# Two small-head attentions: projections and attention in one block, with the parts of q and k stored batch by batch

## What was changed

The block of the projections is gone. A class `Projections` gives each engine its part, and `small_head_attention` runs these parts at the head of its own block, with its own PSUM banks. ScalarE writes `hi` and VectorE `lo`, straight from PSUM in layer 0; in layer 2 VectorE multiplies from PSUM and `full` has two slots. The fill of `q_stack` moves from VectorE to GpSimd, ahead of the other two fills, and SyncE waits for all three. Batch 0 is stored in two portions, heads 0 to 3 first; batches 1, 2 and 3 are stored in steps -1, 0 and 1, between the loads of groups. Cut diff (`end` and the new semaphores' names are left out):

```diff
-def small_head_projections(nc, g, stacks, hd, wq, wk, wv, wq_swapped=None, wk_swapped=None):
...
+class Projections:
+    def __init__(self, nc, g, hd, wq, wk, wv, wq_swapped, wk_swapped):
+        self.nc, self.s, self.g, self.hd = nc, g.s, g, hd
+        self.rope = wq_swapped is not None
+        self.heads = P // hd
+        self.parts = self.heads // 16
+        self.per_b = [wq, wq_swapped, wk, wk_swapped] if self.rope else [wq, wk]
+        self.wv = wv
+        self.taken = self.s["taken" if self.rope else "split"]
+        self.q_scr, self.k_scr = (g.scratch[n].rearrange("(b e r) t -> b e r t", b=B, e=self.heads) for n in "qk")
+    def buffers(self):
+        g = self.g
+        return (g.sb("full", [P, 2, 2, T], F32), g.sb("hi", [P, 2, N], F32), g.sb("lo", [P, 2, N], F32),
+                g.sb("rope", [P, 2, T], F32))
+    def use(self, full, hi, lo, rope_t, banks):
+        self.full, self.hi, self.lo, self.rope_t, self.banks = full, hi, lo, rope_t, banks
+    def task(self, b, kind):
+        return b * (len(self.per_b) + 1) + kind
+    def bank(self, b, kind):
+        return self.banks[self.task(b, kind) % len(self.banks)]
+    def tensor(self, pe):
+        s, nc, g, n_form = self.s, self.nc, self.g, len(self.per_b)
+        def wait_taken(n):
+            b, kind = divmod(n, n_form + 1)
+            if kind == n_form:
+                pe.wait_ge(s["evac"].sem, s["evac"].at(b + 1))
+            else:
+                pe.wait_ge(self.taken.sem, self.taken.at(b * n_form + kind + 1))
+        pe.wait_ge(s["late"].sem, s["late"].at(LATE))
+        for b in range(B):
+            for kind, w in enumerate(self.per_b + [self.wv]):
+                n, bank = self.task(b, kind), self.bank(b, kind)
+                if n >= len(self.banks):
+                    wait_taken(n - len(self.banks))
+                if kind < n_form:
+                    mm = nc.tensor.matmul(bank, g.square(w), g.hT[:, cols(b)], start=True, stop=True)
+                else:
+                    for t in range(T // P):
+                        at = b * T + t * P
+                        mm = nc.tensor.matmul(bank[:, t * P:(t + 1) * P], g.hT[:, at:at + P], g.square(w),
+                                              start=True, stop=True)
+                mm.then_inc(s["mm"].sem, 1)
+        pe.wait_ge(s["evac"].sem, s["evac"].at(B))
+        pe.wait_ge(self.taken.sem, self.taken.at(B * n_form))
+    def scalar(self, act):
+        s, nc, g, parts = self.s, self.nc, self.g, self.parts
+        for b in range(B):
+            for i in range(2):
+                n = 2 * b + i
+                if self.rope:
+                    act.wait_ge(s["full"].sem, s["full"].at(n + 1))
+                    source = self.full[:, n % 2, 0]
+                else:
+                    act.wait_ge(s["mm"].sem, s["mm"].at(self.task(b, i) + 1))
+                    source = self.bank(b, i)
+                nc.scalar.activation(self.hi[:, i, cols(b)].bitcast(F32R), source, ACT.Copy).then_inc(s["hi"].sem, 1)
+            act.wait_ge(s["mm"].sem, s["mm"].at(self.task(b, len(self.per_b)) + 1))
+            nc.scalar.activation(
+                by_part(g.v_tok, parts)[:, b * parts:(b + 1) * parts],
+                self.bank(b, len(self.per_b)).rearrange("p (t i w) -> p i t w", t=T // P, i=parts), ACT.Copy
+            ).then_inc(s["evac"].sem, 1)
+    def vector(self, dve):
+        s, v, n_form = self.s, self.nc.vector, len(self.per_b)
+        def low(n):
+            b, i = n // 2, n % 2
+            dve.wait_ge(s["hi"].sem, s["hi"].at(n + 1))
+            source = self.full[:, n % 2, 0] if self.rope else self.bank(b, i)
+            v.tensor_tensor(self.lo[:, i, cols(b)], source, self.hi[:, i, cols(b)], ALU.subtract
+                            ).then_inc(s["split"].sem, 1)
+        def turn(n):
+            b, i = n // 2, n % 2
+            if n >= 2:
+                dve.wait_ge(s["split"].sem, s["split"].at(n - 1))
+            for form in range(2):
+                dve.wait_ge(s["mm"].sem, s["mm"].at(self.task(b, 2 * i + form) + 1))
+                v.tensor_tensor(self.full[:, n % 2, form], self.bank(b, 2 * i + form), self.rope_t[:, form], ALU.mult
+                                ).then_inc(s["taken"].sem, 1)
+            dve.wait_ge(s["taken"].sem, s["taken"].at(2 * n + 2))
+            v.tensor_tensor(self.full[:, n % 2, 0], self.full[:, n % 2, 0], self.full[:, n % 2, 1], ALU.add
+                            ).then_inc(s["full"].sem, 1)
+        if self.rope:
+            dve.wait_ge(s["dma"].sem, s["dma"].at(16))
+        for n in range(2 * B):
+            if self.rope:
+                turn(n)
+                if n:
+                    low(n - 1)
+            else:
+                low(n)
+        if self.rope:
+            low(2 * B - 1)
+    def store(self, sp, b, first, last, name):
+        s, hd = self.s, self.hd
+        for i, (scr, parts) in enumerate(((self.q_scr, (self.hi, self.hi, self.lo)),
+                                          (self.k_scr, (self.hi, self.lo, self.hi)))):
+            sp.wait_ge(s["split"].sem, s["split"].at(2 * b + i + 1))
+            for r, part in enumerate(parts):
+                sp.dma_start(scr[b, first:last, r * hd:(r + 1) * hd, :], part[first * hd:last * hd, i, cols(b)]
+                             ).then_inc(s[name].sem, 16)
+    STORED = 16 * 6
...
+def small_head_attention(nc, g, stacks, hd, scale, wq, wk, wv, wq_swapped=None, wk_swapped=None):
     s = g.s
+    differential = wq_swapped is not None
+    projections = Projections(nc, g, hd, wq, wk, wv, wq_swapped, wk_swapped)
+    full, hi, lo, rope = projections.buffers()
     heads = P // hd
     NG = B * heads // 4
     K1 = 3 * hd
...
     ST_BANKS = 3
     half = [slice(64 * h, 64 * h + 64) for h in range(2)]
     qs, ks, vg = stacks
-    with g.sb("probs", [P, KT, 4, T], F32) as probs, \
+    with full as full, hi as hi, lo as lo, rope as rope, \
+         g.sb("probs", [P, KT, 4, T], F32) as probs, \
          g.sb("neg_max", [P, 2, TILES], F32) as neg_max, \
          g.sb("max_parts", [TILES, 2, 2, P], F32) as max_parts, \
          g.sb("raw", [P, 2, T], F32) as raw, \
...
          g.pb("scoresT", [P, ST_BANKS, T], F32) as st_ps, \
          g.pb("values", [P, T], F32) as o_ps, \
          nc.Block() as block:
+        projections.use(full, hi, lo, rope, [sc_ps[:, n // 2, n % 2] for n in range(4)]
+                        + [st_ps[:, n] for n in range(ST_BANKS)] + [o_ps[:]])
         def group(i, p, d=0):
...
         @block.sync
         def _(sp):
+            def stored(name):
+                sp.wait_ge(s[name].sem, s[name].at(projections.STORED))
             def step(i, p):
+                now = i * BODY + p if isinstance(i, int) else None
+                if now == -3:
+                    projections.store(sp, 0, 0, 4, "store_first")
+                    projections.store(sp, 0, 4, heads, "store0")
+                    stored("store_first")
+                if now == -2:
+                    stored("store0")
+                if now == 1:
+                    stored("store1")
                 if at := group(i, p, 3):
                     gi, gp, n = at
...
                         for h in range(2):
                             own = dst[64 * h:64 * h + K1, gp]
                             sp.dma_start(own.bitcast(F32), src[h]).then_inc(s[f"load{gp}"].sem, 16)
+                if now in (-1, 0, 1):
+                    projections.store(sp, now + 2, 0, heads, f"store{now + 2}")
+                if now == 3:
+                    stored("store2")
+                    stored("store3")
                 if at := group(i, p, 1):
                     gi, gp, n = at
...
                                          max_parts[PAIRS * h:PAIRS * (h + 1), gp % 2, r]
                                          ).then_inc(s[f"rows{gp % 2}"].sem, 16)
+            if differential:
+                sp.dma_start(rope[:], g.dram["rope"]).then_inc(s["dma"].sem, 16)
+            sp.wait_ge(s["zeros"].sem, s["zeros"].at(3))
             steps(sp, step)
         @block.gpsimd
         def _(pool):
+            nc.gpsimd.memset(qs[:].bitcast(F32), 0.0).then_inc(s["zeros"].sem, 1)
+            nc.gpsimd.memset(ks[:].bitcast(F32), 1.0).then_inc(s["zeros"].sem, 1)
+            nc.gpsimd.memset(vg[:], 1.0).then_inc(s["zeros"].sem, 1)
+            pool.wait_ge(s["zeros"].sem, s["zeros"].at(3))
+            pool.wait_ge(s["evac"].sem, s["evac"].at(B))
             by_one = g.all_ones[:, 0:KT * WIDTH].rearrange("p (t j d) -> p t j d", t=KT, d=HD_V)
             minus_lam = g.neg_lam[:].unsqueeze(2).unsqueeze(3).broadcast_to([P, KT, 4 // PAIR, HD_V])
...
                         nc.scalar.activation(raw[:, gp % 2], o_ps[:], ACT.Identity,
                                              bias=g.den_eps(hd)).then_inc(s["raw"].sem, 1)
+            projections.scalar(act)
             steps(act, step)
         @block.vector
...
```

(36 more changed lines are left out.)

## The program it belongs to

```python
h = _layernorm(x, axis=-1) * (1 + ca) + sa
# layer 0
q, k, v = (h @ W.T for W in (Wq, Wk, Wv))        # 16 heads of 8
out = softmax(q @ k.T * 8 ** -0.5) @ v           # per head
# layer 2
q = _rope_interleaved((h @ Wq.T).reshape(b, t, 32, 4), cos, sin)
k = _rope_interleaved((h @ Wk.T).reshape(b, t, 32, 4), cos, sin)
attn1, attn2 = attend(q1, k1), attend(q2, k2)    # even and odd heads, shared v
a = attn1 - lam * attn2
```

## Baseline

| quantity | value |
| --- | --- |
| median of 3 runs | 2062.18 us (2061.71 to 2063.32) |
| the profiled execution: own time, span | 2064.4 us, 2062.6 us |
| TensorE (PE) busy | 1781.2 us, 86% |
| VectorE (DVE) busy | 1325.7 us, 64% |
| ScalarE (ACT) busy | 1175.8 us, 57% |
| GpSimd (POOL) busy | 395.1 us, 19% |
| mean granted TensorE clock | 0.923 of full speed |

### Its profile

The page is one execution under the profiler, slowest core; times in us unless marked ns, Lnnn a source line. Parts: engine busy times, 40 slices in busy tenths (PEclk is TensorE's granted clock), DMA queues, the critical chain, the costliest instruction groups (busy, mean ns, idle before and its releaser), DMA issues. The chain is left out here.

```text
span 2062.6 us, 31436 instructions
## 1 busy us (share of the span) xinstructions
PE 1781.2 (86%) x9938; PEld 1015.8 (49%) x9938; DVE 1325.7 (64%) x2205; ACT 1175.8 (57%) x2103; POOL 395.1 (19%) x396
## 2 busy tenths in 40 slices
PE   6499978999599999999889884999999868987897
PEld 3133346777266555565567741333333324635675
DVE  3588834666456656664467767888888635525676
ACT  3277767777255555555554451777777854254443
POOL 1000004343032223333133320000000000002333
PEclk8699988999699999999899995999999988897998
DMA  3311011210100000000021113000000000000320
GB/s 126 131 34 33 25 32 55 80 61 21 44 5 4 5 2 5 4 2 2 24 99 64 69 41 108 21 17 18 19 17 20 6 0 1 1 0 23 106 76 41
DMA packets 43402, 74.42 MB, mean 36 GB/s; under 512 B 9040, under 2 KB 25096, under 8 KB 39688
## 3 DMA queue, kind: packets, MB, share of 16 engines
q1 hardware_dynamic: 43296, 73.06, 10.8%
HBM read 58.13 MB, written 13.85 MB: 35 GB/s over the span
## 5 line engine op out<-in xcount | busy, mean ns | idle before, releaser
L547 ACT ACTIVATE probs<-scoresT 128x512 f32<-128x512 f32 x768 | 416.6, 595 | 193.6 <-PE scoresT L643 186.3
L571 DVE TENSOR_REDUCE neg_max<-scores 128x2 f32<-128x1024 f32 x384 | 459.6, 1223 | 98.3 <-PE scores L631 97.0
L1073 PE MATMUL up_ps<-h_parts,w_up_parts 128*128 128x512 f32 x1200 | 321.9, 422 | 40.2 <-POOL w_down_parts L1271 31.8
L1073 PEld LDWEIGHTS up_ps<-h_parts,w_up_parts 128*128 128x128 f32 x1200 | 243.0, 205 | 106.0 <-issue 39.6
L1209 DVE TENSOR_TENSOR hidden_parts<-hidden,hidden_parts 128x512 fp32r<-128x512 f32 x232 | 191.1, 844 | 79.4 <-ACT hidden_parts L1130 74.7
L643 PE MATMUL scoresT<-q_stack,k_stack 64*128 64x512 f32 x768 | 194.5, 503 | 39.4 <-ACT probs L547 38.3
L631 PE MATMUL scores<-k_stack,q_stack 62*128 62x512 f32 x768 | 167.4, 453 | 60.0 <-DMA k_stack<-scratch_k 39.2
L1081 PE MATMUL down_ps<-hidden_parts,w_down_parts 128*128 128x512 f32 x792 | 206.9, 404 | 4.4 <-DVE hidden_parts L1209 4.1
L654 PE MATMUL values<-probs,v_group 128*32 128x512 f32 x1536 | 206.4, 610 | 0.4 <-ACT probs L547 0.4
L643 PEld LDWEIGHTS scoresT<-q_stack,k_stack 64*128 64x128 f32 x768 | 72.8, 186 | 254.8 <-ACT probs L547 236.4
L1611 DVE CUSTOM_DVE_ANT_0 biased<-scores,alibi 128x128 bf16<-128x128 f32 (+3 forms) x256 | 114.7, 485 | 117.1 <-PE scores L1716 117.1
(11 more groups left out here) (243 smaller groups left out, 2521.8 us busy)
## 6 DMA issues: line engine op xcount, KB each, us to landing
weights_of<-scratch_comb SPq DMA_DIRECT2D x25, 1024.0 KB, 4.8
scratch_q<-hi SPq DMA_DIRECT2D x16, 256.0 KB
scratch_k<-hi SPq DMA_DIRECT2D x16, 256.0 KB
q_stack<-scratch_q SPq DMA_DIRECT2D x32, 96.0 KB
k_stack<-scratch_k SPq DMA_DIRECT2D x32, 96.0 KB
q_stack<-max_parts SPq DMA_DIRECT2D x192, 4.0 KB
q_stack<-scratch_q SPq DMA_DIRECT2D x64, 48.0 KB
k_stack<-scratch_k SPq DMA_DIRECT2D x64, 48.0 KB
```

The source lines that it names most:

```text
L547: nc.scalar.activation(probs[:, kt, j], st_ps[:, (TILES * gp + t) % ST_BANKS], ACT.Exp, scale=scale).then_inc(s["exp"].sem, 1)
L571: nc.vector.tensor_reduce(neg_max[:, gp % 2].rearrange("p (h c) -> p h c", h=2)[:, :, u], sc_ps[:, ring_slot(p, name)], X, ALU.max, negate ...
L1073: mm = nc.tensor.matmul(up_ps[:, n % 4], wup[:, q, w_part, k, t * P:(t + 1) * P], hp[:, h_part, cols(c)], start=w_part + h_part == 0, stop ...
```

## On the chip

The edit saved 1.2% of the run time.

The changed kernel takes 2038.33 us (median of 5 runs, 2034.53 to 2040.12), against 2062.18 us before (median of 5 runs, 2053.85 to 2063.46; the three runs of the table above are among them). The ratio is 0.9884, 95% interval 0.9862 to 0.9907: faster by 1.16%, about 24 us, with an interval of some 19 to 28 us. The profiled execution took 2035.45 us, its span is 2033.7 us.

The account below looks back on a forecast made before the run. Ahead of the scores, q and k stores then loads were taken to bound the first attention, VectorE's five passes per half the second. Gains of 10.5 + 12 - 1 = 21.5 us gave 2040.5 us, range 2034 to 2049.

Parts of the forecast that it names:

- its 12 us in the second attention: Second attention: VectorE's work ends at about 1248.5 and scores start there instead of at 1260.24, 12 us gained.
- First attention, forecast 10.5 us: First attention: fills, twelve store issues, then loads put first scores at about 60 instead of 70.64, 10.5 us earlier.
- fills 8.8 us: First attention: three fills in a row on GpSimd, 3.51 + 3.51 + 1.80 us, with no store before them, until 47.7.
- about 7 us: First attention: twelve store issues of at most 0.66 us each after the fills, ending at 54.7 to 55.6.
- 4 us and 1 us for the stores in flight: First attention: loads take 4.0 us as before, plus one microsecond for stores still in flight, before first scores.
- near 1226 in the old trace: Second attention: the table of rotations was estimated to land only near 1226, despite the fill and cast leaving VectorE.
- 22.5 us: Second attention: with the cast on ScalarE, VectorE's four passes leave 2.8 us of 3.25 per half, 22.5 in all.
- charged 1 us: Both attentions: three later stores run beside the first groups; maxima transfers may queue behind them, 1 us in all.
- strongest rival: Both attentions: each later set delays its group's maxima 5.4 us, 32 us lost, about 2072 us; chance of slower 0.04.
- 21.5 us forecast: Whole kernel: the summed gain, 10.5 + 12 - 1 = 21.5 us, giving 2040.5 us.

## Afterwards

### Why the prediction was right

The forecast was 2040.5 us, range 2034 to 2049; measured were 2038.33 us.

**The main cause.** The first group of each attention waits for the stores of batch 0 alone, and those of batches 1 to 3 run behind the first groups. Two kernels that differ in nothing else show it. With batch 0 in one portion and all four sets stored before the first load, the first score matmul came 34.54 us after the first fill in the first attention and 33.71 us in the second; with the later sets stored between the loads it came at 19.76 and 24.53 us. The overlap is worth 14.78 + 9.18 = 23.96 us. With the overlap alone taken out of the changed kernel it took 2067.67 us, 0.31% (0.16 to 0.46%) more than the kernel before. The forecast had this mechanism right: its 12 us in the second attention were 7.5 us of stores and loads hidden behind VectorE and 4.3 us from an earlier end of VectorE's work, and the runs gave 9.2 us for the overlap and 4.2 us for the rest, less 0.5 us for the division in two portions.

**The other parts nearly cancel.** The three fills in a row ahead of the stores cost the first attention: with the same 24 stores ahead of the loads it stood at 34.54 us where the kernel before had 31.76, 2.8 us lost, most of it because the first store goes 8.7 us after the first fill instead of 6.3. With SyncE waiting for the fills just before the loads, and no longer before the stores, the first scores came 17.38 us after the first fill instead of 22.80. The cheaper passes of VectorE and the merged block gain 37.90 - 33.71 = 4.2 us in the second. The division of batch 0 in two portions costs 3.0 and 0.5 us. Together: 23.96 - 2.78 + 4.19 - 3.52 = 21.85 us. This agrees with the two stretches by construction, since each term is a difference between two of the kernels; its worth is in the sizes of the terms, read from one execution each.

**First attention, forecast 10.5 us, measured 8.96.** The steps were right in kind: fills 8.8 us (8.73 measured), then twelve issues, then loads. The term mis-sized is that of the issues, "about 7 us", with 7.9 us as its upper end (twelve of at most 0.66 us), and 43.92 to 52.96, 9.04 us, measured: an issue took 0.6 to 0.75 us at first and 0.77 to 0.83 us in the second portion. That 0.66 us is no upper bound stood in the trace of before, where the next pair, with the first six stores just issued, took 0.94 us each:

```profile
49.21 1.88 SPq L404 DMA_DIRECT2D scratch_q<-hi  x2
```

The loads took 4.9 us, as forecast (4 us and 1 us for the stores in flight). That the second portion stands on the path of the first group was in the sum, but not seen as a loss; with batch 0 in one portion the first attention started 3.04 us sooner.

The Trainium skill, page "DMA: Bandwidth & Descriptors", section "Issuing engines are not separate DMA queues", says that the time a sequencer takes to initiate a DMA "is usually small relative to the DMA itself". For one transfer the trace does not contradict it: an issue of 0.6 us stands against 2.1 to 3.4 us from the last issue to the first load behind it. For a row of them it says too little: the twelve held SyncE for 9.04 us, and six issues of 64 KB took 4.1 us, as long as six of 256 KB.

**Second attention, forecast 12 us, measured 12.89.** VectorE was forecast to start near 1226 in the old trace, 3.7 us into the block, when the table of rotations has landed, and did at 3.5. The eight halves (q and k of four batches) were put at 22.5 us and took 1210.24 to 1231.93, 21.69 us. That VectorE, not the transfers, sets this start is shown twice: loads that were issued 3.76 us earlier, with batch 0 in one portion, moved it by 0.48 us only, and the cast put back on VectorE moved the first reduction by 3.68 us.

**Later stores.** The forecast charged 1 us for the stores of batches 1 to 3 beside the first groups. Its strongest rival had each of them hold up the maxima of a group for 5.4 us, three times in each attention, a loss of 32 us. Neither is there. From the first score matmul on, the second attention lasts 392.9 us before and after, and the first 207.8 and 208.0 us up to the transposes of its output. The small transfers of maxima seldom end a wait: over the whole kernel the waits of TensorE's weight loads that they ended add up to 3.4 us (4 waits) after and 1.9 us (2 waits) before, although each set of stores, 1.5 MB, is issued ahead of such transfers on the same engine.

**The total.** 21.85 us would be 2040.3 us from the median of before. The measured difference of 23.85 us has that inside its interval of 19 to 28 us; the 2 us between them are within what unchanged stretches scatter by, 3.7 us in the setup and 3.6 us in the experts between the two profiled executions. That the sum came so near, 21.5 us forecast and 21.85 measured, is in part luck: the first attention was forecast 1.54 us too high, the second 0.89 us too low, and the 1 us charged for the later stores was not there.

### What to carry to other kernels

When a phase writes through memory what the next phase reads, the first reader should wait for what it reads, not for the whole phase: this was worth 24 us here, more than all else in the change together. Do not cut a transfer smaller for the sake of the first reader before counting the issues that come ahead of it, and let SyncE wait for fills that only the loads need just before the loads, not before the stores. Read gains of a few microseconds from the start of the block to the instruction that the change moves, and take care that it is the one the chain goes through: two stretches that nobody had edited moved by more than such gains.

### What the runs showed of the hardware that was not expected

- The cost of an issue on SyncE follows the number of transfers, not their size: six of 64 KB took 4.1 us, six of 256 KB 4.0 us, and the next ones, right behind the first six, 0.77 us each for 192 KB. The same data in 30 stores instead of 24 took 25.4 us instead of 21.8 us from the first store to the first load (44.87 to 66.64 with batch 0 in one portion).
- After the last of a run of stores, 2.1 to 3.4 us pass before the first load is issued: 51.72 to 55.08 in the first attention and 1218.86 to 1220.94 in the second, for the same six stores of 256 KB, the kernel with one portion. Why they differ was not tried.
- In the first 24 us behind the first score matmul the granted clock was 0.50 in both attentions, whether TensorE had just stood idle for 18.9 us (first attention before) or had been busy for 10.3 of the 15 us ahead of it at a clock of 0.92 (second attention after).
- The same experts code was granted a TensorE clock of 0.91 in one execution and of 1.00 in another over 40 us, and the stretch from the layer 1 attention to the layer 2 fills lasted between 223.3 and 229.6 us in the profiled executions. The last two groups of the first attention show the same: 1.00 over 8 us in one execution, 0.80 in another. What decides it stays open.
